# One chunk of a split group computed whole in fp32, its product kept in a half-empty buffer (DLRM tower with three CIN layers)

## The chip, the cores and the metric

The kernel runs on 1 core of a Trainium2 chip. The metric is the device time of one execution in microseconds, as the median of several. In what follows PE is TensorE, DVE is VectorE, ACT is ScalarE, POOL is GpSimd and SP the engine that issues most DMAs.

## The reference, cut to what matters

For 1024 rows, 39 embeddings of 16 numbers are gathered. Three layers follow, each of which multiplies every one of the 39 fields with every row of the layer's input and sums the products with weights. All of it is fp32.

```python
x0 = inputs
xk = inputs
for idx, (W, b) in enumerate(params):
    z = jnp.einsum('bhd,bkd,hks->bsd', x0, xk, W) + b[None, :, None]
    z = jax.nn.relu(z)
    if idx != n_layers - 1:
        half = z.shape[1] // 2
        xk = z[:, :half, :]
        direct.append(z[:, half:, :])
    else:
        direct.append(z)
logit = jnp.sum(jnp.concatenate(direct, axis=1), axis=-1)
...
h = jnp.concatenate([z, dense_ctx], axis=1)
h = jnp.maximum(h @ W_top1 + b_top1, 0.0)
h = jnp.maximum(h @ W_top2 + b_top2, 0.0)
y = h @ W_top3
```

## The kernel before, in words

The 1024 rows are cut into 32 tiles of 32 rows, so that a tile has 32 x 16 = 512 columns. A loop over `s` does layer 0 of tile `s`, layer 1 of tile `s-1` and layer 2 of tile `s-2` in one step (the code counts layers from 0; "layer 2's second group" of the change's name is layer 1, group 1 in the code, written (1,1) here). A step's last work, the second half of (2,2) and group (2,4), is done at the head of the next step. Steps 32 and 33 only drain what is left.

A layer's pairs of fields are packed into chunks of 128 partitions. A group is 4 chunks; layers 1 and 2 have 5 groups each, layer 0 has 6 chunks in two groups, of 4 and of 2, and a small extra one (`x_product`, `x_pass`). For every group DVE multiplies (`product`, L714; `half_product`, L724), PE multiplies with the weights and adds up in PSUM. The table `KIND` says how a group reaches PE:

- "W", whole: the fp32 product goes to PE as it is (`whole`, L461). PE runs an fp32 multiplication of one chunk as two matmul instructions.
- "P", split with POOL's help: ACT rounds the product to fp32r (`hi_part`, L922), POOL subtracts (`lo_part`, L418), and PE does three fp32r matmuls per chunk: `high` (L473 and L475) and `low` (L488).
- "V", split by DVE, in halves of 2 chunks: `half_product` writes to PSUM, ACT rounds (`half_hi_part`, L934), DVE subtracts (`half_lo_part`, L738), and PE does three fp32r matmuls per chunk: `half_high` (L498 and L500) and `half_low` (L510).

Group (1,1) is of kind V, groups (1,3) and (2,3) are whole. The order of work is written out by hand in each engine's loop, and semaphores tie the engines together. POOL's loop has, in a step, five `lo_part` and ten gathers for a later tile (L407). After tile 8, 16 and 24 the top network of the last 8 tiles (`top1`, `top2`, `top3`) is done in four pieces in the steps 11 to 14, 19 to 22 and 27 to 30, on PE between `half_low(s, 1, 4, 0)` and `high(s, 2, 1)`.

Full products live in a ring of four places, `prod`, of 4 chunks each. A product may be written when the one before it in its place has been read: `product(s, 2, 1)` takes the place of (0,1), the group of layer 0 that fills only two of its four chunks, and waits for `used[0, 1]` at L712. Where the halves' results live, `half_prod` (one place), `half_hi` and `half_lo` (two places each), is handed on in the same way.

The places in the code that matter here: on PE the step's `whole(s, 1, 3)`, `half_high(s, 1, 1, 1)`, `low(s, 1, 2)`, `half_low(s, 1, 1, 1)`; on DVE `product(s, 1, 3)`, `half_product(s, 1, 1, 1)`, `product(s, 2, 0)`, `half_lo_part(s, 1, 1, 1)` and, a little later, `product(s, 2, 1)`. In the drain (`s = TILES`) the same calls stand in a similar order.

Of the kernel before, what the change touches and what calls it, by code (L numbers as in the profile page):

```python
# [173 lines left out]
def build(nc, table, ids, bases, w0a, w0b, wxa, wxb, w1, w2, w1s, w2s, biases, dense_t, wt1, wt1d, wt2, wt3, out):  # L174
    ctx = ExitStack()
    with ctx:
# [8 lines left out]

        n_split = [WIDTH * len(SPLIT_OF[layer]) for layer in range(3)]
        w0_sb = sb("w0_sb", [ROWS0, CH0, SIZE])
# [249 lines left out]
        def _(pe):  # L437
# [14 lines left out]
            def whole(s, layer, g, start=False, stop=False):  # L452
                if there(s, layer):
                    if start:
                        begin(s, layer)
                    rows, chunks, slot = ROWS0 if layer == 0 else P, chunks_of(layer, g), PROD_SLOT[s, layer, g]
                    pe.wait_ge(made[layer, g], s - layer + 1)
                    for c in chunks:
                        k = c % WIDTH
                        w = w0_sb[:, c, :] if layer == 0 else w_sb[layer][:, WHOLE_OF[layer].index(g) * WIDTH + k, :]  # L460
                        mm = nc.tensor.matmul(z[layer][:], w, prod[0:rows, slot, k, :],  # L461
                                              start=(start and k == 0), stop=(stop and c == chunks[-1]))
                    mm.then_inc(used[layer, g], 1)

            def high(s, layer, g, start=False):
                if there(s, layer):
                    if start:
                        begin(s, layer)
                    slot = PART_SLOT[s, layer, g]
                    pe.wait_ge(hi_made[layer, g], s - layer + 1)  # L470
                    for k in range(WIDTH):
                        n = SPLIT_OF[layer].index(g) * WIDTH + k
                        nc.tensor.matmul(z[layer][:], w_lo[layer][:, n, :], hi[:, slot, k, :],  # L473
                                         start=(start and k == 0), stop=False)
                        mm = nc.tensor.matmul(z[layer][:], w_hi[layer][:, n, :], hi[:, slot, k, :],  # L475
                                              start=False, stop=False)
                    mm.then_inc(high_used[layer, g], 1)

            def low(s, layer, g, stop=False):
                if there(s, layer):  # L480
# [5 lines left out]
                    for k in range(WIDTH):  # L486
                        n = SPLIT_OF[layer].index(g) * WIDTH + k
                        mm = nc.tensor.matmul(z[layer][:], w_hi[layer][:, n, :], lo[:, slot, k, :],  # L488
                                              start=False, stop=(stop and k == WIDTH - 1))
                    mm.then_inc(used[layer, g], 1)  # L490

            def half_high(s, layer, g, half):
                if there(s, layer):
                    at = (s, layer, g, half)
                    pe.wait_ge(half_hi_made[layer, g], count_half(at))
                    for k in range(WIDE):
                        n = SPLIT_OF[layer].index(g) * WIDTH + half * WIDE + k
                        nc.tensor.matmul(z[layer][:], w_lo[layer][:, n, :], half_hi[:, HALF_SLOT[at], k, :],  # L498
                                         start=False, stop=False)
                        mm = nc.tensor.matmul(z[layer][:], w_hi[layer][:, n, :], half_hi[:, HALF_SLOT[at], k, :],  # L500
                                              start=False, stop=False)
                    mm.then_inc(half_high_used[layer, g], 1)

            def half_low(s, layer, g, half, stop=False):
                if there(s, layer):
                    at = (s, layer, g, half)
                    pe.wait_ge(half_lo_made[layer, g], count_half(at))
                    for k in range(WIDE):
                        n = SPLIT_OF[layer].index(g) * WIDTH + half * WIDE + k
# [97 lines left out]
            for s in range(TILES):  # L607
# [84 lines left out]
        def _(dve):  # L692
# [39 lines left out]
            def half_lo_part(s, layer, g, half):  # L732
                if there(s, layer):
# [78 lines left out]
            for s in range(TILES):  # L812
# [80 lines left out]
        def _(act):  # L893
# [303 lines left out]
```

## Time and profile before

| what | value |
|---|---|
| median of 3 runs (lowest, highest) | 1235.42 us (1234.14, 1238.6) |
| the profiled execution: its time, its span | 1233.7 us, 1231.9 us |
| granted TensorE clock, mean | 0.989 |
| PE busy, matmuls | 1166.4 us (95%), 4160 |
| DVE busy | 1137.2 us (92%), 815 instructions |
| POOL busy | 1041.2 us (85%), 483 instructions |
| ACT busy | 832.5 us (68%), 963 instructions |

The span runs from the first instruction to the last; the execution's own time has 1.8 us more around it. Three engines are busy for most of the span, so the shares alone do not say which of them sets the pace; a step's length and who waits for whom do. POOL's share leaves out the time in which it issues its gathers.

### The profile page before, as it was taken

The numbers are of one execution on the slowest core, as the hardware profiler recorded it, in microseconds if no ns is written. First come the engines' busy times: TensorE is split into PE (matmuls) and PEld (weight loads), VectorE is DVE, ScalarE is ACT, GpSimd is POOL, SyncE is SP. The second block draws the span as 40 slices with busy tenths as digits, with TensorE's granted clock in tenths as the row PEclk, the third lists the DMA queues.
The fourth block names the chain that finished last, engine by engine and source line by source line (L and its number), as shares of the span: only waits on it lengthen the run. The fifth ranks groups of instructions, "written<-read, shape, count | busy, mean of one in ns | idle before, by whom it ended". The sixth has DMA issues, their size and how long they took to land.

```text
span 1231.9 us, 13425 instructions
## 1 busy us (share of the span) xinstructions
PE 1166.4 (95%) x4160; PEld 782.8 (64%) x4160; DVE 1137.2 (92%) x815; ACT 832.5 (68%) x963; POOL 1041.2 (85%) x483
## 2 busy tenths in 40 slices
PE   0479999999999999999999999999999999999988
PEld 0145666666666666766666666766666666676765
DVE  2269999999999999999999999999999999999985
ACT  1146776677777776767776776777677777767753
POOL 6668999999999998889999999889999999756763
PEclk9879999999999999999999999999999999999999
DMA  7778888777877887677788877878887787775410
GB/s 223 169 170 195 177 190 183 179 175 171 172 173 178 186 174 169 147 181 171 169 195 172 181 164 165 179 165 177 182 182 172 164 187 176 168 159 139 120 39 1
DMA packets 137118, 204.52 MB, mean 166 GB/s; under 512 B 77426, under 2 KB 83238, under 8 KB 124502
## 3 DMA queue, kind: packets, MB, share of 16 engines
q1 hardware_dynamic: 120334, 188.74, 69.0%
q10 hardware_dynamic: 6472, 12.27, 3.5%
q0 software_dynamic: 10240, 2.64, 1.9%
q8 instruction: 33, 0.54, 0.2%
q14 instruction: 39, 0.32, 0.1%
HBM read 191.33 MB, written 12.26 MB: 165 GB/s over the span
## 4 chain that ended last, share of the span: by engine, by line
PE 64%; DVE 19%; issue 9%; DMA 4%; ACT 2%; POOL 1%; SPq 0%; DVEq 0%; ACTq 0%; POOLq 0%
PE z L461 21%; DVE prod L714 8%; PE z L473 8%; PE z L488 8%; PE z L475 8%; DVE half_lo L738 6%; PE z L510 5%; PE z L500 5%; PE z L498 5%; DVE half_prod L724 4%; DMA x_spread<-x_dram 2%; DMA x_dram<-x 1%; PE z L533 1%; PE z L544 1%; POOL gathered L407 1%
## 5 line engine op out<-in xcount | busy, mean ns | idle before, releaser
L418 POOL TENSOR_TENSOR lo<-prod,hi 128x2048 fp32r<-128x2048 f32 x159 | 734.3, 4618 | 91.8 <-ACT hi L922 68.9
L714 DVE TENSOR_TENSOR prod<-x_slice,x_spread 128x2048 f32<-128x2048 f32 x224 | 510.6, 2280 | 17.3 <-DMA x_spread<-x_dram 10.3
L461 PE MATMUL z<-prod,w_sb 128*128 128x512 f32 x896 | 413.1, 602 | 47.0 <-DVE prod L714 47.0
L407 POOL DMA_INDIRECT gathered<-table,idx x320 | 306.8, 959 | 81.5 <-issue 68.0
L922 ACT CAST hi<-prod 128x2048 fp32r<-128x2048 f32 x160 | 304.9, 1906 | 70.5 <-DVE prod L714 68.5
L461 PEld LDWEIGHTS z<-prod,w_sb 128*128 128x128 f32 x896 | 172.5, 193 | 217.9 <-issue 206.6
L934 ACT CAST half_hi<-half_prod 128x1024 fp32r<-128x1024 f32 x192 | 194.8, 1015 | 168.8 <-DVE half_prod L724 153.7
L473 PE MATMUL z<-hi,w_lo 128*128 128x512 f32 x640 | 258.0, 403 | 12.9 <-ACT hi L922 12.9
L475 PE MATMUL z<-hi,w_hi 128*128 128x512 f32 x640 | 254.6, 398 | 0.0
L738 DVE TENSOR_TENSOR half_lo<-half_prod,half_hi 128x1024 fp32r<-128x1024 f32 x192 | 233.6, 1217 | 19.1 <-ACT half_hi L934 19.0
L724 DVE TENSOR_TENSOR half_prod<-x_slice,x_spread 128x1024 f32<-128x1024 f32 x192 | 235.6, 1227 | 3.4
L912 ACT COPY x_slice<-x_spread 128x512 f32<-128x512 f32 x320 | 184.4, 591 | 60.2 <-DVE prod L714 52.1
L498 PE MATMUL z<-half_hi,w_lo 128*128 128x512 f32 x384 | 176.5, 460 | 0.0
L488 PE MATMUL z<-lo,w_hi 128*128 128x512 f32 x640 | 176.2, 397 | 0.2 <-POOL lo L418 0.2
L473 PEld LDWEIGHTS z<-hi,w_lo 128*128 128x128 f32 x640 | 121.2, 189 | 49.3 <-ACT hi L922 12.3
L500 PE MATMUL z<-half_hi,w_hi 128*128 128x512 f32 x384 | 151.6, 395 | 0.0
L488 PEld LDWEIGHTS z<-lo,w_hi 128*128 128x128 f32 x640 | 120.2, 188 | 35.9 <-issue 7.9
L475 PEld LDWEIGHTS z<-hi,w_hi 128*128 128x128 f32 x640 | 121.5, 190 | 28.0
L510 PE MATMUL z<-half_lo,w_hi 128*128 128x512 f32 x384 | 133.9, 429 | 1.4 <-DVE half_lo L738 0.7
L714 DVE TENSOR_TENSOR prod<-x_slice,x_rot 128x2048 f32<-128x2048 f32 x64 | 111.9, 1748 | 22.5 <-ACT x_slice L910 12.2
L510 PEld LDWEIGHTS z<-half_lo,w_hi 128*128 128x128 f32 x384 | 71.4, 188 | 34.1 <-issue 14.4
L498 PEld LDWEIGHTS z<-half_hi,w_lo 128*128 128x128 f32 x384 | 72.4, 189 | 30.1 <-issue 14.8
(55 smaller groups left out, 458.5 us busy)
## 6 DMA issues: line engine op xcount, KB each, us to landing
x_spread<-x_dram SPq DMA_DIRECT2D x64, 1024.0 KB
x_spread<-x_dram SPq DMA_DIRECT2D x160, 256.0 KB, 5.8
x_rot<-x_dram SPq DMA_DIRECT2D x32, 768.0 KB
x_rot<-x_dram SPq DMA_DIRECT2D x32, 384.0 KB
x_dram<-x ACTq DMA_DIRECT2D x64, 128.0 KB, 3.7
x_left<-x_dram SPq DMA_DIRECT2D x96, 80.0 KB
x_right<-x_dram SPq DMA_DIRECT2D x96, 80.0 KB
x_left<-x_dram SPq DMA_DIRECT2D x32, 192.0 KB
```

Of the source, the lines that this page charges most:

```text
L407: pool.indirect_dma_start(gathered[:, slot, k, :], None, table, bass.IndirectOffsetOnAxis(idx[:, t * FETCHES + k:t * FETCHES + k + 1], 0)) ...
L418: nc.gpsimd.tensor_tensor(lo[:, slot], prod[:, PROD_SLOT[at]], hi[:, slot], ALU.subtract).then_inc(lo_made[layer, g], 1)
L461: mm = nc.tensor.matmul(z[layer][:], w, prod[0:rows, slot, k, :], start=(start and k == 0), stop=(stop and c == chunks[-1]))
L473: nc.tensor.matmul(z[layer][:], w_lo[layer][:, n, :], hi[:, slot, k, :], start=(start and k == 0), stop=False)
L475: mm = nc.tensor.matmul(z[layer][:], w_hi[layer][:, n, :], hi[:, slot, k, :], start=False, stop=False)
L488: mm = nc.tensor.matmul(z[layer][:], w_hi[layer][:, n, :], lo[:, slot, k, :], start=False, stop=(stop and k == WIDTH - 1))
L498: nc.tensor.matmul(z[layer][:], w_lo[layer][:, n, :], half_hi[:, HALF_SLOT[at], k, :], start=False, stop=False)
L510: mm = nc.tensor.matmul(z[layer][:], w_hi[layer][:, n, :], half_lo[:, HALF_SLOT[at], k, :], start=False, stop=(stop and k == WIDE - 1))
L714: nc.vector.tensor_tensor(prod[0:ROWS0 if layer == 0 else P, slot, 0:len(chunks), :], left, right, ALU.mult).then_inc(made[layer, g], 1)
L724: nc.vector.tensor_tensor(half_prod[:], left, right, ALU.mult).then_inc(half_made[layer, g], 1)
L738: nc.vector.tensor_tensor(half_lo[:, slot], half_prod[:], half_hi[:, slot], ALU.subtract).then_inc(half_lo_made[layer, g], 1)
L922: nc.scalar.copy(hi[:, slot], prod[:, PROD_SLOT[at]]).then_inc(hi_made[layer, g], 1)
```

## The change

Chunk 3 of group (1,1) is no longer split. Its weights move from the split arrays to the whole ones (`WHOLE`, `SPLIT`; layer 1 has 5 whole chunks and 15 split ones, before 4 and 16). DVE writes its product by itself (`one_product_made`), into the fourth chunk of the place of (0,1), which is free there. PE multiplies it in fp32 right behind `whole(s, 1, 3)` (`one_pass`). The second half of (1,1) is left with one chunk: its product, its rounding on ACT, its subtraction on DVE are 512 wide where they were 1024, and its PE passes are three matmuls where they were six. `product(s, 2, 1)`, next in that place, waits for `one_used` as well. In step 32, where layer 0 has no work left, the product lies in the first chunk of `x0_rot`.

```diff
+ONE = (1, 1, WIDTH - 1)
+CHUNKS = [[(g, k) for g in range(GROUPS[layer]) for k in range(WIDTH)] for layer in range(3)]
+WHOLE = [[(g, k) for g, k in CHUNKS[layer] if KIND[layer][g] == "W" or (layer, g, k) == ONE] for layer in range(3)]
+SPLIT = [[at for at in CHUNKS[layer] if at not in WHOLE[layer]] for layer in range(3)]
...
+def half_chunks(layer, g, half):
+
+    return [k for k in range(half * WIDE, half * WIDE + WIDE) if (layer, g, k) != ONE]
...
+        def one_product(s):
+            return prod[:, PROD_SLOT[s, 0, 1], WIDTH - 1, :] if s < TILES else x0_rot[:, 0, :]
...
+            def one_pass(s):
+
+                layer, g, k = ONE
+                if there(s, layer):
+                    pe.wait_ge(one_made, s - layer + 1)
+                    nc.tensor.matmul(z[layer][:], w_sb[layer][:, WHOLE[layer].index((g, k)), :], one_product(s),
+                                     start=False, stop=False).then_inc(one_used, 1)
...
                 whole(s, 1, 3)
+                one_pass(s)
                 half_high(s, 1, 1, 1)
...
                         dve.wait_ge((lo_made if held[1:] in BY_POOL else used)[held[1:]], count(held))
+                        if held[1:] == (0, 1) and there(held[0], ONE[0]):
+                            dve.wait_ge(one_used, count((held[0], ONE[0])))
...
-                    left, right = factors(s, layer, g, chunks_of(layer, g)[half * WIDE:(half + 1) * WIDE])
-                    nc.vector.tensor_tensor(half_prod[:], left, right, ALU.mult).then_inc(half_made[layer, g], 1)
+                    n = len(half_chunks(layer, g, half))
+                    left, right = factors(s, layer, g, chunks_of(layer, g)[half * WIDE:half * WIDE + n])
+                    nc.vector.tensor_tensor(half_prod[:, 0:n], left, right, ALU.mult).then_inc(half_made[layer, g], 1)
+
+            def one_product_made(s):
+                layer, g, k = ONE
+                if there(s, layer):
+                    if s == TILES:
+                        dve.wait_ge(made[0, 0], TILES)
+                    left, right = factors(s, layer, g, chunks_of(layer, g)[k:k + 1])
+                    nc.vector.tensor_tensor(one_product(s), left[:, 0, :], right[:, 0, :], ALU.mult).then_inc(one_made, 1)
...
-                    nc.vector.tensor_tensor(half_lo[:, slot], half_prod[:], half_hi[:, slot],
+                    n = len(half_chunks(layer, g, half))
+                    nc.vector.tensor_tensor(half_lo[:, slot, 0:n], half_prod[:, 0:n], half_hi[:, slot, 0:n],
...
                 product(s, 1, 3)
+                one_product_made(s)
                 half_product(s, 1, 1, 1)
...
-                    nc.scalar.copy(half_hi[:, HALF_SLOT[at]], half_prod[:]).then_inc(half_hi_made[layer, g], 1)
+                    n = len(half_chunks(layer, g, half))
+                    nc.scalar.copy(half_hi[:, HALF_SLOT[at], 0:n], half_prod[:, 0:n]).then_inc(half_hi_made[layer, g], 1)
```

The order on PE from `whole(s, 1, 3)` to `half_low(s, 1, 1, 1)` in a full step, before (L461 whole, L498 and L500 half_high, L488 low of (1,2), L510 half_low; `made13` and the like are the semaphores of the groups):

```order
L461 MATMUL z<-prod,w_sb 128x512 [waits made13]
L461 MATMUL z<-prod,w_sb 128x512 x3
L498 MATMUL z<-half_hi,w_lo 128x512 [waits half_hi_made11]
L500 MATMUL z<-half_hi,w_hi 128x512
L498 MATMUL z<-half_hi,w_lo 128x512
L500 MATMUL z<-half_hi,w_hi 128x512
L488 MATMUL z<-lo,w_hi 128x512 [waits lo_made12]
L488 MATMUL z<-lo,w_hi 128x512 x3
L510 MATMUL z<-half_lo,w_hi 128x512 [waits half_lo_made11]
L510 MATMUL z<-half_lo,w_hi 128x512
```

The same place after (the lines have new numbers: L474 whole, L532 one_pass, L511 and L513 half_high, L501 low, L523 half_low):

```order
L474 MATMUL z<-prod,w_sb 128x512 [waits made13]
L474 MATMUL z<-prod,w_sb 128x512 x3
L532 MATMUL z<-prod,w_sb 128x512 [waits one_made]
L511 MATMUL z<-half_hi,w_lo 128x512 [waits half_hi_made11]
L513 MATMUL z<-half_hi,w_hi 128x512
L501 MATMUL z<-lo,w_hi 128x512 [waits lo_made12]
L501 MATMUL z<-lo,w_hi 128x512 x3
L523 MATMUL z<-half_lo,w_hi 128x512 [waits half_lo_made11]
```

A fifth fp32 chunk stands behind the four of (1,3), and three fp32r matmuls are gone. The order lists an fp32 matmul once; the trace has two instructions for it.

On DVE from `product(s, 1, 3)` to `product(s, 2, 1)` in a full step, before (L714 product, L724 half_product, L738 half_lo_part, L776 sum_direct):

```order
L714 TENSOR_TENSOR prod<-x_slice,x_spread 128x2048 [waits slice_made,x1_landed,used00]
L724 TENSOR_TENSOR half_prod<-x_slice,x_spread 128x1024 [waits slice_made,x1_landed,half_lo_made11]
L714 TENSOR_TENSOR prod<-x_slice,x_spread 128x2048 [waits slice_made,x2_landed,lo_made10]
L738 TENSOR_TENSOR half_lo<-half_prod,half_hi 128x1024 [waits half_hi_made11,half_low_used02]
L776 TENSOR_REDUCE pooled<-direct 128x32 [waits left_z1]
L724 TENSOR_TENSOR half_prod<-x_slice,x_spread 128x1024 [waits slice_made,x1_landed,half_lo_made11]
L714 TENSOR_TENSOR prod<-x_slice,x_spread 128x2048 [waits slice_made,x2_landed,used01]
```

The same place after (L739 product, L758 one_product_made, L750 half_product, L773 half_lo_part, L811 sum_direct):

```order
L739 TENSOR_TENSOR prod<-x_slice,x_spread 128x2048 [waits slice_made,x1_landed,used00]
L758 TENSOR_TENSOR prod<-x_slice,x_spread 128x512 [waits slice_made,x1_landed]
L750 TENSOR_TENSOR half_prod<-x_slice,x_spread 128x512 [waits slice_made,x1_landed,half_lo_made11]
L739 TENSOR_TENSOR prod<-x_slice,x_spread 128x2048 [waits slice_made,x2_landed,lo_made10]
L773 TENSOR_TENSOR half_lo<-half_prod,half_hi 128x512 [waits half_hi_made11,half_low_used02]
L811 TENSOR_REDUCE pooled<-direct 128x32 [waits left_z1]
L750 TENSOR_TENSOR half_prod<-x_slice,x_spread 128x1024 [waits slice_made,x1_landed,half_lo_made11]
L739 TENSOR_TENSOR prod<-x_slice,x_spread 128x2048 [waits x2_landed,slice_made,one_used,used01]
```

One instruction of 512 is new, two of 1024 have become 512 wide, and the last product of the piece, `product(s, 2, 1)`, waits for PE's `one_pass` of the same step (`one_used`) besides `used01`.

## Rows read from the trace of the kernel before

**Rows 1.** Busy time in a stretch: us, each engine's busy us, PEclk, DMA share, GB/s.
```profile
core 0: us, PE busy (x) PEld busy (x) DVE busy (x) ACT busy (x) POOL busy (x), PEclk, DMA share, GB/s
140.00:410.00 270.00, 269.52 (x960) 179.12 (x959) 268.98 (x193) 197.15 (x224) 250.21 (x115) 1.00 0.80 176
```

**Rows 2.** Timeline of PE (start us, us, instruction): `x_pass` in steps 3, 11, 15, 19.
```profile
134.80 0.80 PE L518 MATMUL z<-half_hi,wx 120*128 120x512 f32 x1
...
416.11 0.80 PE L518 MATMUL z<-half_hi,wx 120*128 120x512 f32 x1
...
565.01 0.80 PE L518 MATMUL z<-half_hi,wx 120*128 120x512 f32 x1
...
703.52 0.80 PE L518 MATMUL z<-half_hi,wx 120*128 120x512 f32 x1
```

**Rows 3.** Chain of waits (start us, us, what), step 16: `whole(1,3)`, then `low(1,2)`.
```profile
605.57 3.43 PE z L461 x8
...
609.92 0.93 PE z L488 x4
```

**Rows 4.** Groups by line and shape: count | busy us, mean ns | idle before.
```profile
L724 DVE TENSOR_TENSOR half_prod<-x_slice,x_spread 128x1024 f32<-128x1024 f32 x192 | 235.6, 1227 | 3.4
L738 DVE TENSOR_TENSOR half_lo<-half_prod,half_hi 128x1024 fp32r<-128x1024 f32 x192 | 233.6, 1217 | 19.1 <-ACT half_hi L934 19.0
L934 ACT CAST half_hi<-half_prod 128x1024 fp32r<-128x1024 f32 x192 | 194.8, 1015 | 168.8 <-DVE half_prod L724 153.7 <-PE z L500 12.1 <-ACT h L991 1.4
...
L749 DVE TENSOR_TENSOR half_prod<-x_slice,x_right 120x512 f32<-120x512 f32 x32 | 22.4, 699 | 3.5 <-ACT x_slice L908 2.5
...
L758 DVE TENSOR_TENSOR half_hi<-half_prod,half_hi 40x512 fp32r<-40x512 f32 x32 | 21.6, 674 | 1.6 <-ACT half_hi L941 1.6
...
L941 ACT CAST half_hi<-half_prod 120x512 fp32r<-120x512 f32 x32 | 18.8, 587 | 0.9 <-DVE half_prod L749 0.8
```

**Rows 5.** Timeline of POOL: `lo_part(1,0)` and `lo_part(2,1)` of step 16, `lo_part(1,0)` of step 19.
```profile
594.88 4.63 POOL L418 TENSOR_TENSOR lo<-prod,hi 128x2048 fp32r<-128x2048 f32 x1
...
615.97 4.60 POOL L418 TENSOR_TENSOR lo<-prod,hi 128x2048 fp32r<-128x2048 f32 x1
...
699.96 4.61 POOL L418 TENSOR_TENSOR lo<-prod,hi 128x2048 fp32r<-128x2048 f32 x1
```

**Rows 6.** Timeline of DVE: `product(2,1)` in steps 4, 16 and 31.
```profile
180.38 2.28 DVE L714 TENSOR_TENSOR prod<-x_slice,x_spread 128x2048 f32<-128x2048 f32 x1
...
608.46 2.27 DVE L714 TENSOR_TENSOR prod<-x_slice,x_spread 128x2048 f32<-128x2048 f32 x1
...
1146.82 2.28 DVE L714 TENSOR_TENSOR prod<-x_slice,x_spread 128x2048 f32<-128x2048 f32 x1
```

**Rows 7.** Timeline of PE: `whole(1,3)` in steps 4 and 31; step 16's `high(2,1)` and `low(2,1)` begin.
```profile
175.50 3.59 PE L461 MATMUL z<-prod,w_sb 128*128 128x512 f32 x8
...
614.43 0.40 PE L473 MATMUL z<-hi,w_lo 128*128 128x512 f32 x1
...
622.05 1.10 PE L488 MATMUL z<-lo,w_hi 128*128 128x512 f32 x4
...
1144.92 3.60 PE L461 MATMUL z<-prod,w_sb 128*128 128x512 f32 x8
```

**Rows 8.** Timeline of ACT, step 16: `hi_part(2,1)` and `hi_part(2,4)`.
```profile
610.76 1.91 ACT L922 CAST hi<-prod 128x2048 fp32r<-128x2048 f32 x1 [0.20 <-DVE prod L714]
...
620.55 1.90 ACT L922 CAST hi<-prod 128x2048 fp32r<-128x2048 f32 x1
```

**Rows 9.** Timeline, start: DVE's `half_lo_part(1,1,1)`, SP's `spread_x1`, DVE's `product(1,0)` of step 2.
```profile
78.76 1.23 DVE L738 TENSOR_TENSOR half_lo<-half_prod,half_hi 128x1024 fp32r<-128x1024 f32 x1 [1.15 <-ACT half_hi L934]
...
84.92 0.51 SPq L356 DMA_DIRECT2D x_spread<-x_dram  x1
...
92.26 2.29 DVE L714 TENSOR_TENSOR prod<-x_slice,x_spread 128x2048 f32<-128x2048 f32 x1 [2.79 <-issue]
```

**Rows 10.** Timeline, drain: DVE's `half_lo_part(2,2,1)`, PE's `high(2,0)` of step 32.
```profile
1164.17 1.22 DVE L738 TENSOR_TENSOR half_lo<-half_prod,half_hi 128x1024 fp32r<-128x1024 f32 x1 [0.81 <-ACT half_hi L934]
...
1182.37 0.76 PE L473 MATMUL z<-hi,w_lo 128*128 128x512 f32 x1 [3.19 <-ACT hi L922]
```

More of the change, by code:

```diff
@@ L62 @@
 KIND = (("W", "W"), ("P", "V", "P", "W", "V"), ("P", "P", "V", "W", "P"))
-SPLIT_OF = [[g for g in range(GROUPS[layer]) if KIND[layer][g] != "W"] for layer in range(3)]
-WHOLE_OF = [[g for g in range(GROUPS[layer]) if KIND[layer][g] == "W"] for layer in range(3)]
+ONE = (1, 1, WIDTH - 1)
+CHUNKS = [[(g, k) for g in range(GROUPS[layer]) for k in range(WIDTH)] for layer in range(3)]
+WHOLE = [[(g, k) for g, k in CHUNKS[layer] if KIND[layer][g] == "W" or (layer, g, k) == ONE] for layer in range(3)]
+SPLIT = [[at for at in CHUNKS[layer] if at not in WHOLE[layer]] for layer in range(3)]
 KEPT = [(0, 0), (1, 0), (0, 1), (1, 2), (1, 3), (2, 0), (2, 1), (2, 3), (2, 4)]
@@ L184, in sem @@
             return ctx.enter_context(nc.semaphore(name))
-        n_split = [WIDTH * len(SPLIT_OF[layer]) for layer in range(3)]
+        n_split = [len(SPLIT[layer]) for layer in range(3)]
         w0_sb = sb("w0_sb", [ROWS0, CH0, SIZE])
@@ L280, in build @@
         half_low_used = {at: sem(f"half_low_used{at[0]}{at[1]}") for at in IN_HALVES}
+        one_made = sem("one_made")
+        one_used = sem("one_used")
         x1_ready = sem("x1_ready")
@@ L459, in whole @@
                         k = c % WIDTH
-                        w = w0_sb[:, c, :] if layer == 0 else w_sb[layer][:, WHOLE_OF[layer].index(g) * WIDTH + k, :]
+                        w = w0_sb[:, c, :] if layer == 0 else w_sb[layer][:, WHOLE[layer].index((g, k)), :]
                         mm = nc.tensor.matmul(z[layer][:], w, prod[0:rows, slot, k, :],
@@ L471, in high @@
                     for k in range(WIDTH):
-                        n = SPLIT_OF[layer].index(g) * WIDTH + k
+                        n = SPLIT[layer].index((g, k))
                         nc.tensor.matmul(z[layer][:], w_lo[layer][:, n, :], hi[:, slot, k, :],
@@ L486, in low @@
                     for k in range(WIDTH):
-                        n = SPLIT_OF[layer].index(g) * WIDTH + k
+                        n = SPLIT[layer].index((g, k))
                         mm = nc.tensor.matmul(z[layer][:], w_hi[layer][:, n, :], lo[:, slot, k, :],
@@ L495, in half_high @@
                     pe.wait_ge(half_hi_made[layer, g], count_half(at))
-                    for k in range(WIDE):
-                        n = SPLIT_OF[layer].index(g) * WIDTH + half * WIDE + k
+                    for k, chunk in enumerate(half_chunks(layer, g, half)):
+                        n = SPLIT[layer].index((g, chunk))
                         nc.tensor.matmul(z[layer][:], w_lo[layer][:, n, :], half_hi[:, HALF_SLOT[at], k, :],
@@ L507, in half_low @@
                     pe.wait_ge(half_lo_made[layer, g], count_half(at))
-                    for k in range(WIDE):
-                        n = SPLIT_OF[layer].index(g) * WIDTH + half * WIDE + k
+                    for k, chunk in enumerate(half_chunks(layer, g, half)):
+                        n = SPLIT[layer].index((g, chunk))
                         mm = nc.tensor.matmul(z[layer][:], w_hi[layer][:, n, :], half_lo[:, HALF_SLOT[at], k, :],
-                                              start=False, stop=(stop and k == WIDE - 1))
+                                              start=False, stop=(stop and chunk == WIDTH - 1))
                     mm.then_inc(half_low_used[layer, g], 1)
+            def one_pass(s):
[4 more added lines that the diff above has]
+                                     start=False, stop=False).then_inc(one_used, 1)
             def x_pass(s, stop=False):
@@ L654, in _ @@
             whole(s, 1, 3)
+            one_pass(s)
             half_high(s, 1, 1, 1)
@@ L849, in _ @@
             product(s, 1, 3)
+            one_product_made(s)
             half_product(s, 1, 1, 1)
@@ L1154, in spread_weights, with pick @@
         return padded.reshape(R, NI, C, NJ, SIZE).transpose(2, 0, 1, 3, 4).reshape(P, NI, NJ, SIZE)
-    def pick(w, groups):
-        return w[:, groups].reshape(P, len(groups) * NJ, SIZE)
+    def pick(w, chunks):
+        return np.stack([w[:, g, k] for g, k in chunks], 1)
     def swap(w, axis):
@@ L1175 @@
         "wxb": np.concatenate([wxb] * 3),
-        "w1": pick(w1, WHOLE_OF[1]),
-        "w2": pick(w2, WHOLE_OF[2]),
-        "w1s": pick(w1, SPLIT_OF[1]),
-        "w2s": pick(w2, SPLIT_OF[2]),
+        "w1": pick(w1, WHOLE[1]),
+        "w2": pick(w2, WHOLE[2]),
+        "w1s": pick(w1, SPLIT[1]),
+        "w2s": pick(w2, SPLIT[2]),
         "biases": np.concatenate([columns(v) for v in (given["L0_rec_b0"], swap(given["L0_rec_b1"], 0),
```

## The prediction

> **What bounds the kernel now.** I first read the busy time by stretches. From 140 to 410 us PE is busy for 269.52 of 270 us, but so is DVE for 268.98 of them [rows 1]: shares cannot tell which one is the bound, and the length of a step has to. PE's `x_pass` runs once a step, so its starts give that length on PE's timeline [rows 2]. From step 3 to 11 eight steps take 416.11 - 134.80 = 281.31 us, 35.16 each. From step 15 to 19 four take 703.52 - 565.01 = 138.51 us, 34.63 each.
>
> What PE alone needs follows from the chain of waits, where matmuls stand at their pipelined pace [rows 3]: 8 fp32 instructions (four chunks) in 3.43 us, 0.429 each, and 4 fp32r in 0.93 us, 0.233 each. A step without a top piece has 28 of the first and 97 of the second kind: 12.0 + 22.6 = 34.6 us. So the later steps are PE's own, with no gap in them, and the early ones are 0.53 us longer than PE's work. In steps 3 to 10 something else sets the pace. POOL does not quite: from `lo_part(1,0)` of step 16 to that of step 19, where it never waits, it takes (699.96 - 594.88) / 3 = 35.03 us a step [rows 5]. That leaves DVE, at about 35.16.
>
> The picture is made whole by one quantity, which I call the **lag**: the start of `product(2,1)` on DVE less the end of `whole(1,3)` on PE, in the same step. It is 180.38 - 179.09 = +1.29 us in step 4, 608.46 - 609.00 = -0.54 in step 16, and 1146.82 - 1148.52 = -1.70 in step 31 [rows 3, 6, 7]. Up to step 11 PE is fed just in time. The top pieces hold PE up from then on, DVE gets ahead, and loses about 0.5 us of that in each step without one. Three engines lie within 0.5 us of each other: what the change saves on DVE counts only before step 11, what it adds on PE counts after it.
>
> **The change on PE.** Per step two fp32 instructions come in, 2 x 0.429 = 0.86 us, and three fp32r matmuls go, 3 x 0.233 = 0.70 us [rows 3]. PE's step becomes 0.16 us longer: 34.63 to 34.79. The new one stands in a row of fp32 matmuls, as in the priced rows, so no other price is needed. Steps 11 to 31 are 21 steps on PE: **+3.4 us**.
>
> The Trainium skill (FP8 and Floating Point Precision, TensorE Precision Notes) says that true FP32 takes four passes through the array. With four passes at 0.233 us a chunk would be 0.93 us, the step 0.23 us longer, and the sum 1.5 us higher. The rows have 0.86, not 0.93, and I go by them.
>
> **The change on DVE and ACT.** A 1024-wide product in halves costs 1.227 us, a 512-wide one 0.699: two of these for one of the former is +0.17. The subtraction falls from 1.217 to about 0.674: -0.54. DVE saves 0.37 us a step, and nothing is added to POOL. ACT's rounding falls from 1.015 to 0.587 [rows 4]; ACT is off the path except at the start. DVE's step becomes about 34.8 us, like PE's, and POOL's 35.03 is then the longest of the three.
>
> *Start.* In step 1 DVE runs one thing after the other and waits 1.15 us for ACT at `half_lo_part(1,1,1)`; `spread_x1` leaves at 84.92, once the last half product of (1,4) is made, and DVE stands still for 2.79 us before `product(1,0)` of step 2 at 92.26 [rows 9]. So that chain sets when step 2 begins. In it 1.23 + 1.02 + 1.22 = 3.5 us become 0.70 + 0.70 + 0.59 + 0.67 = 2.7 [rows 4]: **-0.8 us**. Bounds: 0, if the transfer lands when it did, and -0.9, as DVE's neighbours overlap by a little.
>
> *Steps 3 to 11.* At POOL's 35.03 in place of 35.16, eight steps gain 1.0 us. About 0.5 us more comes once, because DVE's lateness at the end of that stretch goes too: **-1.5 us**. Bounds: -1.0 without that, and 8 x (35.16 - 34.79) = -3.0, if POOL has slack enough that PE's pace holds.
>
> **The new wait.** `product(2,1)` may now start only when `one_pass` has ended: 0.86 us after the end of `whole(1,3)`, and I add 0.1 for the release. The lag is never under +0.96. In step 16 DVE will stand 1.5 us later against PE, in step 31 by 2.66. Queued behind that product on DVE are `half_lo_part(1,4,0)` and all that follows; who waits first is PE's `high(2,1)`. Its input is ready 4.21 us after the product's start (608.46 to the end of ACT's 610.76 + 1.91) [rows 6, 8], so 0.96 + 4.21 = 5.17 after `whole(1,3)`. PE comes to it 614.43 - 609.00 = 5.43 after that now [rows 3, 7], and 5.59 with the change. 0.42 us is left, so PE doesn't stop there.
>
> Late next is POOL. ACT's `hi_part(2,4)` ends at 622.45, 13.99 us after `product(2,1)` began [rows 6, 8]. From that POOL needs four fifths of its 35.03 us round to the next step's `lo_part(2,1)`, and 4.60 us for it [rows 5]: 0.96 + 13.99 + 28.0 + 4.6 + 0.1 = 47.7 us after `whole(1,3)`. PE's next `low(2,1)` comes 34.79 + 13.05 + 0.16 = 48.0 after it (13.05 is 622.05 - 609.00) [rows 3, 7]. 0.3 us is spare, and POOL falls back 0.24 a step against PE. In the two rows of four steps without a top piece (15 to 18, 23 to 26) PE will wait about 0.25 us in each row: **+0.5 us**. Bounds: 0, and 8 x 0.24 = +1.9.
>
> *Drain.* DVE's lead of 1.70 us in step 31 was worth something: it comes to `half_lo_part(2,2,1)` 0.81 us before ACT is ready, and from there DVE and ACT set the time, for PE then waits 3.19 us for `hi_part(2,0)` [rows 10]. With the lead gone DVE arrives 2.66 - 0.81 = 1.85 us late against PE; its shorter subtraction in step 32 and a wait that shrinks give back some 0.6: **+1.2 us**. Bounds: 0 and +1.9.
>
> **The sum.** -0.8 - 1.5 + 3.4 + 0.5 + 1.2 = +2.8 us. On the profiled execution, 1233.7 us (span 1231.9 and 1.8 around it), this is 1236.5. That execution lies 1.7 us under the median of 1235.42, so the median becomes **1238.2 us**. With the bounds: -0.9 - 3.0 + 3.4 + 0 + 0 = -0.5, or 1234.9; and 0 - 1.0 + 3.4 + 1.9 + 1.9 = +6.2, or 1241.6.
>
> **The rivals.**
>
> *The new wait starves PE in every step (slower).* Place: `one_used` at `product(2,1)`, then ACT's rounding, then `high(2,1)`. It decides from a release 0.52 us after the end of `one_pass` instead of my 0.1, where the 0.42 us is used up; each 0.1 us beyond costs 0.1 us in 30 steps. At 0.8 us it is 30 x 0.28 = +8.4 on top: 1246.6. For it: no row shows this product released by PE. Against it: ACT's 610.76 follows DVE's product (608.46 + 2.27) by 0.03 us [rows 6, 8]. Chance 0.11.
>
> *The early gain does not come.* DMAs or POOL hold steps 2 to 10 where they are, and PE's 0.16 us comes on top there too: 31 x 0.16 + 0.5 + 1.2 = +6.7, or 1242.1. Against it: DVE's 268.98 of 270 us in that stretch [rows 1]. Chance 0.08.
>
> *DVE's saving is worth more.* PE's pace holds in the early steps and the drain does not follow DVE: the lower bound, 1234.9. For it: three engines so close that 0.2 us decides. Chance 0.15.
>
> *DVE is the bound all along (faster).* Then 31 x 0.37 + 0.8 = 12.3 us go: 1223.1. Against it stands PE's 34.63 us a step, equal to its own work [rows 2, 3]. Chance 0.05.
>
> **How the numbers follow.** The forecast keeps 0.61. A change of 0.5% is about what a measurement of this kernel can tell from none: 6.2 us, so the borders are 1229.2 and 1241.6. Faster 0.05 (the last rival). Slower 0.15: the first rival and half of the second. The rest, 0.80, is within. The range takes in the forecast's bounds, the second and the third rival and a run's scatter: 1233.8 to 1242.2.
>
> **What would show it.** Steps 15 to 19 at 34.8 to 35.0 us on PE; 3 to 11 at about 35.0; a lag near +1.0 in all steps, also after top pieces, with DVE waiting there for PE; the 512-wide subtraction near 0.67 us and its product near 0.70; 4128 matmuls, 96 fewer of fp32r and 64 more of fp32; PE's wait in the drain longer than 3.19 us. I am wrong if PE shows waits at `high(2,1)` in steady steps, if the early steps stay at 35.16, or if later steps fall below 34.63.

## The result, and the profile after

The changed kernel takes 1244.21 us in the median of 4 runs (1242.99 to 1244.7); the kernel before, measured beside it, 1234.78 us (4 runs). The ratio is 1.0067, with a 95% interval of 1.0053 to 1.0081: slower by 0.67% (the medians differ by 9.4 us). The forecast was 1238.2 us, no measurable change, with a range that ended at 1242.2. It was wrong.

The profiled execution takes 1243.83 us, its span is 1242.0 us, the mean granted clock 0.989 as before. PE has 4128 matmuls as expected.

Busy time by stretches, in the columns of [rows 1]; first the early steps, then steps 15 to 18:

```profile
140.00:410.00 270.00, 268.73 (x954) 178.28 (x953) 265.76 (x201) 192.04 (x223) 249.41 (x115) 1.00 0.82 176
570.00:700.00 130.00, 129.57 (x461) 85.88 (x461) 126.86 (x97) 91.92 (x108) 118.82 (x56) 1.00 0.80 173
```

DVE is busy for 265.76 us where it was busy for 268.98 [rows 1]. It has less to do, and PE is not busier for it: it too has gained gaps, 1.27 us where it had 0.48. Idle time has appeared on both engines at once, so each now waits for something that it did not wait for before. `x_pass` on PE in steps 3, 11, 15 and 19, as [rows 2] has it:

```profile
136.37 0.80 PE L539 MATMUL z<-half_hi,wx 120*128 120x512 f32 x1
417.89 0.80 PE L539 MATMUL z<-half_hi,wx 120*128 120x512 f32 x1
567.56 0.80 PE L539 MATMUL z<-half_hi,wx 120*128 120x512 f32 x1
708.38 0.80 PE L539 MATMUL z<-half_hi,wx 120*128 120x512 f32 x1
```

From 3 to 11 eight steps take 281.52 us, 35.19 each (35.16 before: nothing gained). From 15 to 19 four take 140.82, 35.21 each, where it was 34.63 and the prediction said 34.8 to 35.0. So PE's step has grown by 0.58 us where its own work grew by 0.16.

The groups whose shape changed, in the columns of [rows 4] (L750 half_product, L773 half_lo_part, L758 the new product, L972 ACT's rounding):

```profile
L750 DVE TENSOR_TENSOR half_prod<-x_slice,x_spread 128x512 f32<-128x512 f32 x32 | 22.0, 688 | 0.0
L773 DVE TENSOR_TENSOR half_lo<-half_prod,half_hi 128x512 fp32r<-128x512 f32 x32 | 21.7, 680 | 0.7 <-ACT half_hi L972 0.7
L758 DVE TENSOR_TENSOR prod<-x_slice,x_spread 128x512 f32<-128x512 f32 x31 | 21.1, 680 | 0.0
L972 ACT CAST half_hi<-half_prod 128x512 fp32r<-128x512 f32 x32 | 18.8, 587 | 22.0 <-DVE half_prod L750 22.0
```

0.69, 0.68, 0.68 and 0.59 us: the prices were right. The time went into waits. One full step shows them on both engines. DVE first, step 7 (start us, us, instruction, idle before):

```profile
278.13 1.22 DVE L773 TENSOR_TENSOR half_lo<-half_prod,half_hi 128x1024 fp32r<-128x1024 f32 x1
...
284.85 0.68 DVE L773 TENSOR_TENSOR half_lo<-half_prod,half_hi 128x512 fp32r<-128x512 f32 x1
285.45 0.68 DVE L811 TENSOR_REDUCE pooled<-direct 128x32 f32<-128x512 f32 x1
286.04 1.23 DVE L750 TENSOR_TENSOR half_prod<-x_slice,x_spread 128x1024 f32<-128x1024 f32 x1
287.32 2.29 DVE L739 TENSOR_TENSOR prod<-x_slice,x_spread 128x2048 f32<-128x2048 f32 x1
289.92 1.22 DVE L773 TENSOR_TENSOR half_lo<-half_prod,half_hi 128x1024 fp32r<-128x1024 f32 x1 [0.31 <-ACT half_hi L972]
```

The first row is `half_lo_part(1,1,0)`, the shorter one `half_lo_part(1,1,1)`; `product(2,1)` starts at 287.32 and `half_lo_part(1,4,0)` then stands 0.31 us for ACT. PE in the same step:

```profile
278.79 0.40 PE L513 MATMUL z<-half_hi,w_hi 128*128 128x512 f32 x1
279.40 0.74 PE L523 MATMUL z<-half_lo,w_hi 128*128 128x512 f32 x2 [0.21 <-DVE half_lo L773]
...
282.77 3.59 PE L474 MATMUL z<-prod,w_sb 128*128 128x512 f32 x8
286.21 1.02 PE L532 MATMUL z<-prod,w_sb 128*128 128x512 f32 x2
```

PE waits at `half_low(1,1,0)` for the subtraction that ended at 278.13 + 1.22 = 279.35. Matmuls at their pace start 0.23 apart, so 279.40 instead of 279.02 is a stall of about 0.4 us. `whole(1,3)` ends at 282.77 + 3.59 = 286.36 and `product(2,1)` starts at 287.32: the lag is +0.96, as forecast, and it is 0.95 in nearly every step, but 1.13 to 1.15 in three (8, 16 and 24).

What fed ACT's delay, on ACT in that step: rounding of (2,0), the two `leave` instructions, the slice for (2,3), rounding of half (1,4,0):

```profile
284.97 1.90 ACT L959 CAST hi<-prod 128x2048 fp32r<-128x2048 f32 x1 [0.49 <-DVE prod L739]
286.77 0.68 ACT L1005 ACTIVATE x<-z,bias_sb 64x512 f32<-64x512 f32 x1
287.48 0.68 ACT L1008 ACTIVATE direct<-z,bias_sb 64x512 f32<-64x512 f32 x1
...
288.19 0.59 ACT L949 COPY x_slice<-x_spread 128x512 f32<-128x512 f32 x1
288.80 1.01 ACT L972 CAST half_hi<-half_prod 128x1024 fp32r<-128x1024 f32 x1
```

This sequence runs from the end of `product(2,0)` without a gap and was not shortened. The same two places in step 16 of the kernel before, ACT's rounding, then DVE's subtraction:

```profile
609.54 1.02 ACT L934 CAST half_hi<-half_prod 128x1024 fp32r<-128x1024 f32 x1
...
610.66 1.23 DVE L738 TENSOR_TENSOR half_lo<-half_prod,half_hi 128x1024 fp32r<-128x1024 f32 x1
```

The rounding ended at 610.56 and DVE began at 610.66, without a gap behind its product [rows 6]. That looks like 0.1 us to spare. But in the changed kernel, where DVE stands waiting for ACT, it also begins 0.11 us behind the end of the rounding (289.92 against 288.80 + 1.01 = 289.81). So 0.1 us is what the release takes, and nothing was spare. The subtraction of (1,1,1) is now 0.54 us shorter, so DVE comes earlier and waits.

In steps with a top piece the pin is plain to see, DVE's `product(2,1)` of step 13 (the profile calls the wait on PE's `one_used` "issue"):

```profile
503.71 2.29 DVE L739 TENSOR_TENSOR prod<-x_slice,x_spread 128x2048 f32<-128x2048 f32 x1 [2.72 <-issue]
```

Before, these were the steps in which DVE gained its lead of up to 1.70 us on PE. In the drain, DVE's `product(2,1)` of step 31 and PE's `high(2,0)` of step 32, as in [rows 10]:

```profile
1158.56 2.29 DVE L739 TENSOR_TENSOR prod<-x_slice,x_spread 128x2048 f32<-128x2048 f32 x1 [1.13 <-issue]
...
1192.53 0.47 PE L486 MATMUL z<-hi,w_lo 128*128 128x512 f32 x1 [2.56 <-ACT hi L959]
```

### The profile page after: what moved, and what is told of

Its sections match the earlier page's. It is cut to its first block, busy times and chain, and to the rows that moved or that the text cites. A ratio compares the mean times of both kernels' runs of the same rounds, so it can differ in the third digit from the quotient of the medians.

```text
span 1242.0 us, 13456 instructions
## 1 busy us (share of the span) xinstructions
PE 1171.3 (94%) x4128; PEld 776.3 (63%) x4128; DVE 1124.7 (91%) x847; ACT 817.7 (66%) x963; POOL 1041.1 (84%) x483
## 4 chain that ended last, share of the span: by engine, by line
PE 46%; DVE 27%; issue 14%; DMA 6%; ACT 5%; POOL 1%; DVEq 0%; SPq 0%; ACTq 0%; POOLq 0%
PE z L474 15%; DVE prod L739 13%; DVE half_lo L773 8%; PE z L486 6%; PE z L488 6%; PE z L501 6%; DVE half_prod L750 4%; PE z L523 3%; PE z L511 3%; PE z L513 3%; DMA x_spread<-x_dram 3%; DMA x_dram<-x 2%; ACT half_hi L972 1%; PE z L532 1%; PE z L554 1%
## 5 line engine op out<-in xcount | busy, mean ns | idle before, releaser
L739 DVE TENSOR_TENSOR prod<-x_slice,x_spread 128x2048 f32<-128x2048 f32 x224 | 511.0, 2282 | 47.1 <-issue 28.6
L474 PE MATMUL z<-prod,w_sb 128*128 128x512 f32 x896 | 410.5, 599 | 48.4 <-DVE prod L739 48.4
L474 PEld LDWEIGHTS z<-prod,w_sb 128*128 128x128 f32 x896 | 172.0, 192 | 217.1 <-issue 205.9
L972 ACT CAST half_hi<-half_prod 128x1024 fp32r<-128x1024 f32 x192 | 180.9, 942 | 176.4 <-DVE half_prod L750 168.5
L488 PE MATMUL z<-hi,w_hi 128*128 128x512 f32 x640 | 255.5, 399 | 0.0
L773 DVE TENSOR_TENSOR half_lo<-half_prod,half_hi 128x1024 fp32r<-128x1024 f32 x192 | 216.3, 1127 | 10.4 <-ACT half_hi L972 10.4
L750 DVE TENSOR_TENSOR half_prod<-x_slice,x_spread 128x1024 f32<-128x1024 f32 x192 | 218.7, 1139 | 3.3
L501 PE MATMUL z<-lo,w_hi 128*128 128x512 f32 x640 | 176.1, 397 | 0.2 <-POOL lo L431 0.2
L511 PE MATMUL z<-half_hi,w_lo 128*128 128x512 f32 x352 | 164.2, 466 | 0.0
L501 PEld LDWEIGHTS z<-lo,w_hi 128*128 128x128 f32 x640 | 120.5, 188 | 35.2 <-issue 7.9
L513 PE MATMUL z<-half_hi,w_hi 128*128 128x512 f32 x352 | 139.4, 396 | 0.0
L488 PEld LDWEIGHTS z<-hi,w_hi 128*128 128x128 f32 x640 | 121.9, 191 | 27.2
L739 DVE TENSOR_TENSOR prod<-x_slice,x_rot 128x2048 f32<-128x2048 f32 x64 | 111.9, 1748 | 21.8 <-ACT x_slice L947 21.8
L523 PE MATMUL z<-half_lo,w_hi 128*128 128x512 f32 x352 | 127.6, 436 | 2.9 <-DVE half_lo L773 2.7
L523 PEld LDWEIGHTS z<-half_lo,w_hi 128*128 128x128 f32 x352 | 64.5, 188 | 37.3 <-issue 14.3
L511 PEld LDWEIGHTS z<-half_hi,w_lo 128*128 128x128 f32 x352 | 66.6, 189 | 28.2 <-issue 15.1
```

Of the source, the lines that this page charges most:

```text
L750: nc.vector.tensor_tensor(half_prod[:, 0:n], left, right, ALU.mult).then_inc(half_made[layer, g], 1)
L773: nc.vector.tensor_tensor(half_lo[:, slot, 0:n], half_prod[:, 0:n], half_hi[:, slot, 0:n], ALU.subtract).then_inc(half_lo_made[layer, g], 1)
```

## The experiments

To compare kernels I cut each profile at one place of the step that all share: the start of the fp32 block on PE, `whole(1,3)` or `one_pass`, whichever comes first. In step 31 it stands at 1144.92 us in the kernel before [rows 7], and at 1154.01 in the changed one. Microseconds:

| kernel | to step 3 | 3 to 11 | 11 to 31 | 31 to the end | span |
|---|---|---|---|---|---|
| before | 140.56 | 281.66 | 722.70 | 86.98 | 1231.9 |
| before, again | 142.11 | 281.63 | 722.72 | 86.74 | 1233.2 |
| after | 142.13 | 281.99 | 729.89 | 87.99 | 1242.0 |
| after, again | 141.62 | 282.30 | 729.85 | 87.83 | 1241.6 |
| pass first | 143.48 | 281.67 | 725.86 | 86.70 | 1237.7 |
| wait alone | 141.30 | 281.60 | 727.45 | 88.54 | 1238.9 |
| ACT order | 139.92 | 279.44 | 726.86 | 87.97 | 1234.2 |
| both | 143.71 | 279.23 | 725.86 | 85.30 | 1234.1 |
| before, ACT order | 144.40 | 280.00 | 722.72 | 85.58 | 1232.7 |
| early steps alone | 141.98 | 279.36 | 722.89 | 86.97 | 1231.2 |

The two shortest ends, 85.30 and 85.58, belong to the two executions that started late among those with ACT's new order; why they are shorter is left open.

**Pass first.** PE's `one_pass` moves ahead of `whole(1,3)`, in the loop and in step 32, so that its place is free 3.43 us sooner. Nothing else changes.

```diff
-                whole(s, 1, 3)
                 one_pass(s)
+                whole(s, 1, 3)
```

> The changed kernel with one edit on PE: the fp32 chunk's pass stands ahead of the four chunks of (1,3) instead of behind them. PE's work stays the same, but the place of (0,1) is free 3.4 us earlier. Theory A (the new wait takes DVE's lead away, and with it steps 15 to 19 and 23 to 27 go at 35.26 instead of 34.79 us): the lag falls below zero again after the top pieces, those steps come to 34.79 us on PE, the drain gives back 1 us; about 1244.2 - 3.9 - 1.0 = 1239.3 us. Theory B (the fp32 chunk on PE costs all of the 9.4 us, by its own length or what follows it there): 1244 us, as PE does the same work.

Measured: 1237.52 us (11 runs), ratio 1.0015 (1.0006 to 1.0024). The lag is free again, and steps 15 to 19 take 34.78 us each, PE's own work with the extra 0.16. Step 16 on PE, then on DVE:

```profile
609.13 1.02 PE L532 MATMUL z<-prod,w_sb 128*128 128x512 f32 x2
609.99 3.60 PE L474 MATMUL z<-prod,w_sb 128*128 128x512 f32 x8
```

```profile
611.62 2.27 DVE L739 TENSOR_TENSOR prod<-x_slice,x_spread 128x2048 f32<-128x2048 f32 x1
614.35 1.23 DVE L773 TENSOR_TENSOR half_lo<-half_prod,half_hi 128x1024 fp32r<-128x1024 f32 x1 [0.46 <-ACT half_hi L972]
```

`product(2,1)` begins 1.97 us ahead of the end of `whole(1,3)`, 613.59. The stretch from 11 to 31 falls from 729.89 to 725.86: with ACT's order as it is, the wait costs 4.0 us, and the 3.16 us left over 722.70 are 20 x 0.158, PE's price. The drain's 1.0 us is gone too. But 3 to 11 stays at 281.67: DVE now waits 0.46 us for ACT in nearly every step (0.81 in one), and its step is 35.25 us where it was 35.20. All that the shorter subtraction saves is lost there.

**Wait alone.** In the kernel before, `product(2,1)` also waits for the last PE pass over half (1,1,1)'s rounded part (`half_high`), which ends 0.93 us after `whole(1,3)`. No work changes.

```diff
                         dve.wait_ge((lo_made if held[1:] in BY_POOL else used)[held[1:]], count(held))
+                        if held[1:] == (0, 1) and there(held[0], 1):
+                            dve.wait_ge(half_high_used[1, 1], HALVES * count((held[0], 1)))
```

> The kernel before with nothing but a wait added: the product of (2,1) also waits until PE has done the first passes of the second half of (1,1), which end 0.93 us after the end of (1,3). No fp32 chunk, no shorter subtraction. Theory A: the lag is held at +1.0 or more; the steps without a top piece go from 34.63 to 35.2 us once the lag has risen to 1.28, which is 2.0 us in steps 16 to 19 and 2.0 us in 24 to 27; the drain, where DVE has lost 2.7 us of lead with 0.8 us to spare, costs 1.9 us; the early steps stay. About 1234.8 + 5.9 = 1240.7 us. Theory B: nothing in it lengthens PE's work, 1234.8 us.

Measured: 1242.8 us (6 runs), ratio 1.0059 (1.0047 to 1.0072). The wait alone costs nearly what the whole change does: +4.75 us from 11 to 31, +1.6 at the end, nothing in the early steps. Step 17, PE's `whole(1,3)` and DVE's `product(2,1)`:

```profile
641.93 3.60 PE L461 MATMUL z<-prod,w_sb 128*128 128x512 f32 x8
```

```profile
646.81 2.28 DVE L716 TENSOR_TENSOR prod<-x_slice,x_spread 128x2048 f32<-128x2048 f32 x1
```

The lag is 646.81 - 645.53 = +1.28 and DVE stands for nothing here: its gap before this product is not there. The wait holds DVE only around the steps with a top piece. It takes away the lead that DVE had there, and behind them PE runs at DVE's 35.20 us, as in the early steps, instead of living on the lead at 34.63.

**ACT order.** The changed kernel; in ACT's loop the rounding of half (1,4,0) moves ahead of the slice for (2,3).

```diff
-                take_slice(s, 2, 3)
                 half_hi_part(s, 1, 4, 0)
+                take_slice(s, 2, 3)
```

> The changed kernel with one edit on ACT: the slice for (2,3) is taken behind the rounding of the first half of (1,4) instead of ahead of it. The new wait stays. Theory A with its second part (DVE's shorter subtraction only makes it wait 0.31 us for ACT's rounding of (1,4), and the ring from DVE to PE and back by the new wait is as long as 35.26 us because of it): DVE's wait of 0.31 us goes, the steps without a top piece fall from 35.26 to POOL's 35.03 us, in some 13 steps; about 1241.2 us, the lag still at +0.95. If ACT is off the path, 1244 us.

Measured: 1239.15 us (12 runs), ratio 1.0026 (1.0018 to 1.0035), 2 us better than expected. The lag is still +0.95, 1.16 in step 16. DVE's gap is gone: in step 16 the product starts at 608.16 and the subtraction follows at its end.

```profile
608.16 2.27 DVE L739 TENSOR_TENSOR prod<-x_slice,x_spread 128x2048 f32<-128x2048 f32 x1
610.36 1.20 DVE L773 TENSOR_TENSOR half_lo<-half_prod,half_hi 128x1024 fp32r<-128x1024 f32 x1
```

Steps 15 to 19 take 34.83 to 35.04 us between the starts of `product(2,1)`, and 3 to 11 takes 279.44 us, 2.2 us less than before: here the early gain that I had forecast appears. POOL waits for nothing in this stretch, and its `lo_part` of one group comes round every 34.93 to 34.98 us, and PE's `x_pass` from step 4 on every 34.93 to 34.97: with DVE freed, the step is POOL's, as the prediction had it. Against the run with both, below, the wait that is left costs 1.0 us from 11 to 31 (726.86 against 725.86).

**Both**, the two edits together.

> Both edits, PE's pass first and ACT's rounding first. Theory A: DVE is rid of both waits; later steps at PE's 34.79 us as in the run with the pass first, early ones at POOL's 35.03 instead of 35.2; about 1237.8 us, some 3 us over the kernel before, which is PE's 0.16 us in 21 steps less the early gain. Theory B: 1244 us.

Measured: 1236.06 us (11 runs), ratio 0.9999 (0.9989 to 1.001). DVE's step is 34.70 us, PE's 34.78 in steps 3 to 6 and in all later ones without a top piece. From 6 to 11 PE's is 34.98; POOL waits for nothing there and takes 34.94 to 35.04 a round. DVE's `product(2,1)` of steps 6 and 7, then PE's `x_pass` of steps 3, 6 and 11:

```profile
250.97 2.28 DVE L739 TENSOR_TENSOR prod<-x_slice,x_spread 128x2048 f32<-128x2048 f32 x1
...
285.67 2.28 DVE L739 TENSOR_TENSOR prod<-x_slice,x_spread 128x2048 f32<-128x2048 f32 x1
```

```profile
137.94 0.80 PE L539 MATMUL z<-half_hi,wx 120*128 120x512 f32 x1
...
242.28 0.80 PE L539 MATMUL z<-half_hi,wx 120*128 120x512 f32 x1
...
417.17 0.80 PE L539 MATMUL z<-half_hi,wx 120*128 120x512 f32 x1
```

From 11 to 31 this kernel costs 3.16 us, PE's price alone; from 3 to 11 it gains 2.4. In sum the runs cannot tell it from the kernel before.

**Before with ACT's order**, as a control: the ACT edit on the kernel before.

> The kernel before with ACT's rounding of half (1,4,0) moved ahead of the slice for (2,3), the same move as in the ACT-order run. Theory A (the rounding is late only because the shorter subtraction brings DVE to it earlier; in the kernel before it had about 0.1 us to spare): the move changes nothing here, within 1.5 us of the kernel before, and the early steps stay at 35.1 to 35.2 us, DVE without a wait at half_lo(1,4,0). Theory B (ACT's order costs the kernel before as well, and the 5 us that the move gave on top of the change have nothing to do with the change): 3 to 5 us faster than before.

Measured: 1234.29 us (10 runs), ratio 0.9994 (0.9982 to 1.0006). DVE's step is 35.17 us, against 35.20 in ACT's old order, with no gap before the subtraction in either. So ACT's order cost the kernel before 0.03 us a step at most; it became a limit when the subtraction shrank, with waits of 0.31 to 0.47 us in most steps without a top piece. The 280.00 us from 3 to 11 in the table are not a faster step: this execution came to step 3 late, with DVE 0.37 us ahead, and spent that lead.

**Each kernel again**, one execution each, for the start.

> The kernel before, unchanged, for its start alone. Theory A (the place where step 3 begins scatters by some 2 to 4 us from one execution to the next, whatever the kernel): its x_pass of step 3 lies anywhere from 134 to 138 us, not at 134.8 as in its first profile. Theory B (the change made the start 1.6 us longer): it lies within 0.5 us of 134.8.

> The changed kernel, unchanged, for its start alone. Theory A (scatter): its x_pass of step 3 lies anywhere from 133.5 to 138 us, not at 136.4 as in its first profile; the rest, from step 3's x_pass to the end, takes the same 1105 us within 1 us. Theory B (the change made the start longer): within 0.5 us of 136.4.

Measured: 1234.99 and 1243.4 us. `x_pass` of step 3 comes at 136.35 us in the kernel before (134.80 in the first profile) and at 135.86 in the changed one (136.37). In the ten profiles the shared place in step 3 lies between 139.92 and 144.40 us, with no order by kernel. Behind step 3 the two executions of a kernel agree within 0.31 us in every column. So the start cannot carry a term of 0.8 us, for or against.

**Early steps alone.** The experiments say where the fp32 chunk pays: before step 11, where DVE sets the pace. So the chunk is whole in steps 1 to 11 and split as before from 12 on, with both orders of the run with both. Its fp32 weights lie in a part of `h1` that is first written in step 12.

```diff
+ONE_STEPS = list(range(1, 12))
...
+    return [k for k in range(half * WIDE, half * WIDE + WIDE) if (layer, g, k) != ONE or s not in ONE_STEPS]
...
+        one_w = h1[:, 2, 0:SIZE]
...
+                if s in ONE_STEPS:
+                    pe.wait_ge(one_made, count_one(s))
+                    nc.tensor.matmul(z[layer][:], one_w, one_product(s),
                                      start=False, stop=False).then_inc(one_used, 1)
```

> The chunk whole in fp32 in steps 1 to 11 alone, split as before from step 12 on, with PE's pass ahead of whole(1,3) and ACT's rounding of (1,4) ahead of the slice, as in the run with both; the chunk's fp32 weights lie in the third part of h1, which is not written before step 12. Theory A (each engine's limit as told: the early steps are worth what the run with both gained there, the later ones cost nothing without the fp32 pass): whole(1,3) of steps 2 to 11 takes 314.0 us against 316.5, of steps 11 to 31 722.7 as before, so 2 to 2.5 us faster than before, 1233.3. Theory B (the early gain is given back at step 12, for the top pieces hold PE up anyway and DVE's lead there is lost): 722.7 grows by what was gained, within 0.5 us of before.

Measured: 1233.51 us (12 runs) against 1235.61, ratio 0.9984 (0.9975 to 0.9994). 3 to 11 takes 279.36 us, 11 to 31 722.89, the end 86.97: the gain of 2.3 us in the early steps is kept and nothing else moves. This is faster than both kernels, if by little. It is not shown to be faster than the kernel before with ACT's order alone: that run's interval (0.9982 to 1.0006) overlaps this one, and only the steps, 34.70 us on DVE here against 35.17 there, speak for the chunk.

## Why the prediction was wrong

- **PE's price, +3.4: right.** With the wait out of the way 11 to 31 costs 3.16 us for 20 steps, 0.158 each, against 0.16 forecast. The two fp32 instructions take 0.86 us (609.99 - 609.13 in the run with the pass first), not the 0.93 that the prediction set against it, four passes at the fp32r price of 0.233.
- **The new wait, +0.5: this step failed.** The lag came out as told, and `high(2,1)` does not wait, as told. But I wrote "Late next is POOL" and looked no further along DVE's queue. Behind `product(2,1)` stands everything that DVE does for the next step, and the tightest of it is `half_lo_part(1,1,0)`, which PE wants at `half_low(1,1,0)`. With the new wait this closes a ring, read from the rows above: `product(2,1)` of step 6 starts at 252.06; the subtraction ends 27.29 us later, at 279.35; PE goes from there to the end of `whole(1,3)` in 7.0, at 286.36; 0.96 later DVE may go on, at 287.32. Read from start to start like this, any round adds up to the step, here 35.26 us; what makes it so long is ACT, for which DVE stands 0.31 us inside the 27.29. With ACT's order changed and the new wait left in, the round is 34.83 to 35.04. Before, no wait tied DVE to PE this closely: it built up a lead under the top pieces, and that lead paid for four steps at 34.63. The new wait takes the lead away, so PE goes at DVE's pace in those steps too, whatever that pace is. The term measured 4.0 us from 11 to 31 instead of 0.5 (729.89 against 725.86 with the pass first). With ACT's rounding out of the way it measured 1.0, within my bounds of 0 and 1.9; whether POOL makes it, as I had worked out, no run shows. The other 3.0 come of both together, since ACT's old order without the wait costs nothing there (725.86 in the run with the pass first as in the run with both).
- **"DVE's step becomes about 34.8 us": failed in this kernel, and this made the wait dear.** It is 34.70 in the run with both, so the arithmetic of the instructions was right. But I had set down ACT as "off the path except at the start". Its rounding of (1,4,0) had next to nothing to spare, and a saving ahead of it is worth no more than that. With ACT in its old order DVE's step is 35.25.
- **Steps 3 to 11, -1.5: not there, for that reason.** They cost 0.3 to 0.7 us more in the changed kernel's two profiles. With ACT's order changed they gain 2.2, within my bounds of -1.0 and -3.0. The rival in which the early gain does not come (1242.1) had this part right, but by DMAs or POOL, not by ACT.
- **The start, -0.8: there, but not to be seen.** From `product(1,0)` of step 1, at 65.98, to `half_product(1,4,0)`, at 80.96, it is 14.98 us; before it was 80.02 - 64.12 = 15.90. Of these 0.92 us the next `product(1,0)` still has 0.7 (93.44 - 65.98 = 27.46, before 92.26 - 64.12 = 28.14). In all ten profiles this round takes 27.41 to 27.70 us with the shorter subtraction and 28.14 to 28.42 without. The start as a whole scatters by 4.5 us.

```profile
65.98 2.29 DVE L739 TENSOR_TENSOR prod<-x_slice,x_spread 128x2048 f32<-128x2048 f32 x1 [10.88 <-DMA x_spread<-x_dram]
...
80.24 0.69 DVE L773 TENSOR_TENSOR half_lo<-half_prod,half_hi 128x512 fp32r<-128x512 f32 x1 [0.72 <-ACT half_hi L972]
80.96 1.23 DVE L750 TENSOR_TENSOR half_prod<-x_slice,x_spread 128x1024 f32<-128x1024 f32 x1
...
93.44 2.29 DVE L739 TENSOR_TENSOR prod<-x_slice,x_spread 128x2048 f32<-128x2048 f32 x1 [3.03 <-DMA x_spread<-x_dram]
```

  These are DVE rows of the changed kernel, in the place of [rows 9]; the 1.15 us wait at `half_lo_part(1,1,1)` there is 0.72 here.
- **The drain, +1.2: right in size.** It is 87.99 against 86.98, +1.0, and with the pass first it goes. What I named to know it by was wrong: PE's wait at `high(2,0)` is 2.56 us, not longer than 3.19, since PE itself arrives 1.7 us later against its own step 31.

Measured by terms, from the first profiles: 1.6 at the start (scatter), 0.3, 3.2 + 4.0 and 1.0 make the 10.1 us between the spans. The 4.0 is the wait's with ACT's old order, as said above. The rival that was nearest, the new wait that starves PE in every step, had the right mechanism in kind, but the wrong place (`high(2,1)` behind ACT's rounding) and the wrong condition (a slow release; the release took the forecast 0.1).

## What to carry to other kernels

A buffer borrowed from another engine's queue is a wait, and the lag at that one place is not its cost. Follow everything behind the waiting instruction round to the releasing engine's next turn, and add up the ring, with what other engines hold up inside it; a ring longer than a step is the new step. Two such delays can cost far more together than apart: here the new wait cost 4.0 us with ACT's and 1.0 without, ACT's 3.0 with the new wait and nothing without, from step 11 to 31. Where two engines lie within 2% of each other, a lead built up in some steps pays for others: look for what stops it being built.

A saving on the bounding engine is worth what its next wait has to spare. Here that was next to nothing, one row further on. Read what is spare against the delay of a release (0.11 us here), not against zero.

Place the pass that frees a borrowed buffer as early as its data allow: one swapped line took the ratio from 1.0067 to 1.0015.

## What the runs showed of the hardware that I had not expected

A DVE instruction of 0.40 us took up to 1.72. It is the subtraction for the dense inputs, 16x256, the one subtraction of DVE in the main loop with both inputs in SBUF. In the changed kernel it runs while POOL issues gathers; in the run with both and in the run with the early steps alone it meets a `lo_part` in step 8. DVE and POOL of the run with both:

```profile
312.44 1.72 DVE L827 TENSOR_TENSOR dense<-dense_sb,dense 16x256 fp32r<-16x256 f32 x1
```

```profile
309.27 4.60 POOL L431 TENSOR_TENSOR lo<-prod,hi 128x2048 fp32r<-128x2048 f32 x1
```

of the run with the early steps alone:

```profile
310.90 1.67 DVE L833 TENSOR_TENSOR dense<-dense_sb,dense 16x256 fp32r<-16x256 f32 x1
```

```profile
307.69 4.60 POOL L437 TENSOR_TENSOR lo<-prod,hi 128x2048 fp32r<-128x2048 f32 x1
```

and of the changed kernel:

```profile
314.52 0.40 DVE L827 TENSOR_TENSOR dense<-dense_sb,dense 16x256 fp32r<-16x256 f32 x1
```

```profile
308.83 4.62 POOL L431 TENSOR_TENSOR lo<-prod,hi 128x2048 fp32r<-128x2048 f32 x1
313.61 0.96 POOL L420 DMA_INDIRECT gathered<-table,idx  x1 [0.16 <-issue]
```

POOL's subtraction ends at 313.87 and DVE's at 314.16 in the first pair, at 312.29 and 312.57 in the second, 0.29 and 0.28 later. The profile counts the standing as busy time, not as a wait. The products and subtractions of the main loop beside it, which have one input in PSUM, keep their 2.28 and 1.22 us next to the same `lo_part`. The Trainium skill (SBUF — State Buffer, SBUF: two separate sides) says that a DVE instruction with two SBUF inputs and a GpSimd instruction that reads SBUF exclude each other for a whole instruction; these rows agree. No kernel was run to move that instruction on purpose.
